# A ternary feed-forward's weights prepared beside the cross attention before it

### What does this kernel compute?

```python
def _L0_xattn_ref(hidden_states, memory_tokens, memory_mask):
    scores = jnp.einsum('bsd,bmd->bsm', hidden_states, memory_tokens) * scale
    scores = jnp.where(memory_mask[:, None, :], scores, neg_inf)
    attn = jax.nn.softmax(scores, axis=-1)
    readout = jnp.einsum('bsm,bmd->bsd', attn, memory_tokens)
    valid_b = jnp.any(memory_mask, axis=-1)
    return jnp.where(valid_b[:, None, None], readout, jnp.zeros_like(readout))

# in _L0_ffn_ref
def _rmsnorm(x):
    return x * jax.lax.rsqrt(jnp.mean(x * x, axis=-1, keepdims=True) + RMS_EPS)
def _act_quant(x):
    scale = 127.0 / jnp.clip(jnp.max(jnp.abs(x), axis=-1, keepdims=True), EPS)
    q = jnp.round(jnp.clip(x * scale, -128.0, 127.0)) / scale
    return x + jax.lax.stop_gradient(q - x)
def _weight_quant(w):
    scale = 1.0 / jnp.clip(jnp.mean(jnp.abs(w)), EPS)
    q = jnp.round(jnp.clip(w * scale, -1.0, 1.0)) / scale
    return w + jax.lax.stop_gradient(q - w)
def _bitlinear(x, w):
    return jnp.einsum('bsi,oi->bso', _act_quant(_rmsnorm(x)), _weight_quant(w))
# gate, up: 512 -> 2048; down: 2048 -> 512
return _bitlinear(jax.nn.silu(_bitlinear(x, w_gate)) * _bitlinear(x, w_up), w_down)

x = x + _L0_xattn_ref(_layernorm(x), ctx_2048, mask)
x = x + _L0_ffn_ref(_layernorm(x), w_gate, w_up, w_down)
x = x + _L1_xattn_ref(_layernorm(x), ...)
x = x + _L1_ffn_ref(_layernorm(x), ...)      # 12 experts, the two best of each token
```

### Which lines change?

- The weights of gate and up become ternary inside the first stage. Each matrix has its own mean (steps 5, 9 and 13). Rounding moves to VectorE, in place in float32; ScalarE then writes the sign of (rounded - magic) as bfloat16, which replaces subtract and clip. The down matrix is rounded and signed inside the first steps of the second stage.
- The row norm of the attention, (x - mean) * rstd, moves from VectorE to ScalarE, with the bias -mean * rstd made by GpSimd.
- The largest magnitude of a centred row comes from a GpSimd subtraction and one VectorE pass, in place of a maximum, a minimum and 16-column work.
- The factors of batches 0 to 3 are made in five pieces within the first stage, and those of batches 4 to 15 in the second stage. Mean and variance come from the aggregate instruction.
- The mask of an empty row is an extra column of the scores. The first stage is unrolled. The splits of the attention's weights on GpSimd move to two in each of steps 2 and 3.
- The two rows of a token lie next to each other in `yrows`, so that the read back is one run of 4 KB.

```diff
+def all_steps(lag, step):
+    for t in range(B + lag):
+        step(lambda k: Batch(None, t - k) if 0 <= t - k < B else None, t)

+        def finish_scales(link, batches, piece):
+            g = nc.gpsimd
+            hi, a, b = (t[:, batches] for t in (xmax, u16[0], u16[1]))
+            r, v, sq, half = rstd[:, batches], var[:, batches], t16[2][:, batches], root[:, batches]
+            if piece == 0:
+                link(g.tensor_scalar(vare[:, batches], v, LN_EPS, None, ALU.add))
+                link(g.tensor_tensor(r, vare[:, batches], half, ALU.pow))
+                link(g.tensor_tensor(sq, r, r, ALU.mult))
...
+        def round_weights(n):
+            m, c = divmod(n, WN)
+            s = slice(c * WCH, (c + 1) * WCH)
+            nc.vector.tensor_scalar(raw[m][:, s], raw[m][:, s], winv[:, m:m + 1], MAGIC, ALU.mult, ALU.add)\
+                .then_inc(w_rounded, 1)
+
+        def sign(act, n):
+            m, c = divmod(n, WN)
+            s = slice(c * WCH, (c + 1) * WCH)
+            act.wait_ge(w_rounded, n + 1)
+            nc.scalar.activation(tern[m][:].rearrange("p k f -> p (k f)")[:, s], raw[m][:, s], ACT.Sign,
+                                 bias=unmagic[:, 0:1]).then_inc(w_signed, 1)
...
+            MEAN = {WN * m + WN + 1: m for m in range(3)}
+            ROUND = {7 + n: n for n in range(2 * WN)}
+            SIGN = {9: 0, 11: 1, 13: 2, 14: 3, 15: 4, 16: 5, 17: 6, 18: 7}
+            SCALES = {8: 0, 9: 1, 10: 2, 11: 3, 14: 4}
             @block.sync
+                    if t < 3 * WN:
+                        load_weights(t)
             @block.scalar
+                    if b := at(1):
+                        act.wait_ge(p1_rstd, b.at(2, 2))
+                        wait(act, p1_xT, b.at(1, -1))
+                        nc.scalar.activation(xn[b.p], b.of(x), ACT.Identity, bias=nb[b.p][:, 0:1],
+                                             scale=rs[b.p][:, 0:1]).then_inc(p1_xn, 1)
...
-                for m in range(3):
-                    act.wait_ge(w_inv, 1)
-                    for c in range(WN):
-                        s = slice(c * WCH, (c + 1) * WCH)
-                        nc.scalar.activation(raw[m][:, s], raw[m][:, s], ACT.Copy, bias=MAGIC,
-                                             scale=winv[:, m:m + 1]).then_inc(w_rounded, 1)
+                    if 1 <= t <= 3 * WN:
+                        magnitude(t - 1)
+                    if t in SIGN:
...
+                        sign(act, SIGN[t])
             @block.gpsimd
+                        nc.gpsimd.tensor_scalar(nb[b.p][:], mv[b.p][:, 0:1], rs[b.p][:, 0:1], -1.0, ALU.mult, ALU.mult)\
                             .then_inc(p1_rstd, 1)
+                    if b := at(3):
+                        pool.wait_ge(p1_done, b.at(1, 1))
+                        wait(pool, p1_ends, b.at(1, -1))
+                        nc.gpsimd.tensor_tensor(xc[b.p], b.of(x), bc(b.col(mean), [P, D]), ALU.subtract)\
+                            .then_inc(p1_centred, 1)
+                    if t in SCALES:
...
+                        finish_scales(link, first, piece)
             @block.vector
-                        nc.vector.tensor_scalar(xn[b.p], b.of(x), mv[b.p][:, 0:1], rs[b.p][:, 0:1],
-                                                ALU.subtract, ALU.mult).then_inc(p1_xn, 1)
...
-                        l4(nc.vector.tensor_tensor(rz[b.p][:], rz[b.p][:], b.col(valid), ALU.mult))
...
-                        nc.vector.tensor_copy(ve[b.p][:], st[b.p][:, 0:1])
...
-                        nc.vector.bn_stats(b.of(stats), b.of(x))
-                        nc.vector.tensor_reduce(b.col(xmax), b.of(x), AX, ALU.max)
-                        nc.vector.tensor_reduce(b.col(xmin), b.of(x), AX, ALU.min).then_inc(p1_done, 1)
+                        l4(nc.vector.bn_stats(b.of(stats), b.of(x)))
+                        nc.vector.bn_aggr(mv_all[:, :, b.off], b.of(stats)).then_inc(p1_done, 1)
...
+                    if b := at(4):
+                        dve.wait_ge(p1_centred, b.at(1, 1))
+                        nc.vector.tensor_reduce(b.col(xmax), xc[b.p], AX, ALU.max, apply_absolute_value=True)\
+                            .then_inc(p1_ends, 1)
+                    if t in ROUND:
+                        dve.wait_ge(w_mean, 2 * (ROUND[t] // WN) + 2)
+                        round_weights(ROUND[t])
# second stage: GpSimd
-                        if b.i is None and b.off < 4:
-                            split(b.off)
+                        if b.i is None and b.off == 0:
+                            for piece in range(4):
+                                finish_scales(pool_chain(pool), second, piece)
+                            finish_scales(pool_chain(pool), second, 4).then_inc(late_scales, 1)
+                        if b.i is None and b.off in (2, 3):
+                            pool.wait_ge(w_signed, 3 * WN)
+                            split(2 * b.off - 4)
+                            split(2 * b.off - 3)
# second stage: ScalarE
+                        if b.i is None and b.off < 2:
+                            sign(act, 2 * WN + 2 * b.off)
+                            sign(act, 2 * WN + 2 * b.off + 1)
# second stage: VectorE
+                    if (b := at(0)) and b.i is None and b.off == 0:
+                        for n in range(2 * WN, 3 * WN):
+                            round_weights(n)
# the read back at the end
-                    sp.dma_start(yg[b % NY], yrows[0:TOPK * B * P, :].rearrange("(s b p) d -> b p s d", s=TOPK, p=P)[b])\
+                    sp.dma_start(yg[b % NY], yrows[0:TOPK * B * P, :].rearrange("(b p s) d -> b p s d", s=TOPK, p=P)[b])\
                         .then_inc(y_back[b % NY], 16)
```

More of the change, by code:

```diff
@@ L32 @@
 EARLY = 12
+FIRST = 4
 ET = EH // P
@@ L156, in build, with pool_chain @@
         xmax = sb("xmax", [P, B])
-        xmin = sb("xmin", [P, B])
+        pool_link = sem("pool_link")
+        chained = Link(None, pool_link)
+        def pool_chain(pool):
+            chained.eng = pool
+            return chained
         def finish_stats(link, batches):
@@ L177, in finish_rstd @@
             return nc.gpsimd.tensor_tensor(rstd[:, batches], vare[:, batches], root[:, batches], ALU.pow)
+        def finish_scales(link, batches, piece):
[6 more added lines that the diff above has]
+                link(g.tensor_tensor(sq, r, r, ALU.mult))
+            elif piece == 1:
+                link(g.tensor_tensor(a, sq, v, ALU.mult))
+                link(g.tensor_scalar(a, a, RMS_EPS, None, ALU.add))
+                link(g.tensor_tensor(b, a, half, ALU.pow))
+                link(g.tensor_tensor(r, r, b, ALU.mult))
+            elif piece == 2:
+                link(g.tensor_tensor(hi, hi, r, ALU.mult))
+                link(g.tensor_scalar(hi, hi, Q_EPS, None, ALU.max))
+                link(g.tensor_tensor(a, hi, half, ALU.pow))
+            elif piece == 3:
+                link(g.tensor_tensor(a, a, a, ALU.mult))
+                link(g.tensor_tensor(a, a, r, ALU.mult))
+                link(g.tensor_scalar(qs[:, batches], a, 127.0, None, ALU.mult))
+                link(g.tensor_scalar(hi, hi, 1.0 / 127.0, None, ALU.mult))
+            else:
+                link(g.tensor_scalar(c1[:, batches], hi, wmean[:, 0:1], None, ALU.mult))
+                link(g.tensor_scalar(c2[:, batches], hi, wmean[:, 1:2], None, ALU.mult))
+                link(g.tensor_tensor(c2sq[:, batches], c2[:, batches], c2[:, batches], ALU.mult))
+                return g.tensor_scalar(c2sq[:, batches], c2sq[:, batches], 1.0 / F, None, ALU.mult)
         early, late = slice(0, EARLY), slice(EARLY, B)
+        first, second = slice(0, FIRST), slice(FIRST, B)
         attn_w = sb("attn_w", [P, 4, 2, KT, D], F16)
@@ L233, in build @@
         u16 = [sb(f"u16_{i}", [P, B], F32, tern_at) for i in range(2)]
+        winv = sb("winv", [P, 3], F32, tern_at)
+        unmagic = sb("unmagic", [P, 1], F32, tern_at)
+        w_rounded, w_signed = sem("w_rounded"), sem("w_signed")
+        shared_sems = len(used_sems)
         ffn_at = ExitStack()
@@ L237, in build @@
         raw.append(attn_w[:].rearrange("p m s k n -> p (m s k n)").bitcast(F32))
-        raw_loaded = [sem(f"raw_loaded{i}") for i in range(3)]
+        raw_loaded = [[sem(f"raw_loaded{i}_{c}") for c in range(WN)] for i in range(3)]
         w_srcs = [wg_in.rearrange("(k p) f -> p k f", p=P), wu_in.rearrange("(k p) f -> p k f", p=P),
@@ L257, in build @@
             rs = [sb(f"rs{i}", [P, 1], F32, part) for i in range(2)]
+            nb = [sb(f"nb{i}", [P, 1], F32, part) for i in range(2)]
             xn = [lnx[:], xh[:].rearrange("p j d -> p (j d)").bitcast(F32)]
@@ L260, in build @@
                    xTp[:].rearrange("p j k t -> p (j k t)").bitcast(F32).rearrange("p (k t) -> p k t", k=KT)]
-            sm = [sb(f"sm{i}", [P, P], F32, part) for i in range(2)]
+            sm = [sb(f"sm{i}", [P, P + 1], F32, part) for i in range(2)]
```

(137 more changed lines are left out.)

79 lines of the change are left out of this document (21 added, 58 removed).

### What did one profiled run look like?

The page is one execution under the profiler, slowest core; times in us unless marked ns, Lnnn a source line. Parts: engine busy times, 40 slices in busy tenths (PEclk is TensorE's granted clock), DMA queues, the critical chain, the costliest instruction groups (busy, mean ns, idle before and its releaser), DMA issues. The chain is left out here.

```text
span 1115.2 us, 25897 instructions
## 1 busy us (share of the span) xinstructions
PE 904.7 (81%) x8688; PEld 563.7 (51%) x8712; DVE 843.8 (76%) x1649; ACT 723.8 (65%) x1270; POOL 521.8 (47%) x569
## 2 busy tenths in 40 slices
PE   4661488999986899999999999999999999724820
PEld 3341133444442466666666666666666666414610
DVE  6999589888882588788787878887788879745536
ACT  2567465676672588877887878788778878602610
POOL 1005453000015655855685577558655854414740
PEclk9886689999998999999999999999999999955965
DMA  8960220000003710001101010111011000044669
GB/s 319 378 206 10 76 76 1 0 0 0 0 1 110 259 34 26 28 29 43 35 14 40 33 42 12 40 33 42 12 40 33 31 14 22 11 143 147 212 232 363
DMA packets 56495, 87.69 MB, mean 79 GB/s; under 512 B 5104, under 2 KB 27632, under 8 KB 55408
## 3 DMA queue, kind: packets, MB, share of 16 engines
q1 hardware_dynamic: 50288, 70.09, 18.4%
q0 software_dynamic: 3840, 12.59, 3.4%
q10 hardware_dynamic: 2304, 4.20, 1.0%
HBM read 59.06 MB, written 27.79 MB: 78 GB/s over the span
## 5 line engine op out<-in xcount | busy, mean ns | idle before, releaser
L948 POOL TENSOR_TENSOR sm<-sm,mx 128x512 f32<-128x512 f32 x128 | 138.1, 1100 | 100.7 <-DVE mx L1144 94.8
L1022 ACT ACTIVATE pT<-bank 128x512 f32<-128x512 f32 x256 | 139.0, 599 | 31.4 <-PE bank L1276 31.4
L1017 ACT ACTIVATE sm<-sm 128x512 f32<-128x512 f32 x256 | 151.0, 641 | 11.1 <-POOL sm L948 10.9
L1276 PE MATMUL bank<-ident_f,sm 128*128 128x128 f32 x1024 | 137.2, 274 | 3.2 <-ACT sm L1017 2.7
L1276 PEld LDWEIGHTS bank<-ident_f,sm 128*128 128x128 f32 x1024 | 116.2, 141 | 25.7 <-ACT sm L1017 7.6
L1139 DVE TENSOR_TENSOR sm<-bank,amask 128x512 f32<-128x512 f32 x128 | 82.4, 685 | 34.9 <-PE bank L1266 33.8
L1151 DVE TENSOR_REDUCE mx<-bank 128x4 f32<-128x512 f32 x128 | 82.2, 684 | 16.1 <-PE bank L1266 16.1
L599 POOL TENSOR_TENSOR rr<-sc,root 128x1 f32<-128x1 f32 x16 | 8.9, 553 | 173.2 <-DVE sc L689 173.2
L1289 PE MATMUL bank<-pT,vaug 128*32 128x128 f32 x2048 | 82.5, 279 | 0.0
L1155 DVE TENSOR_TENSOR sm<-bank,mx 128x512 f32<-128x512 f32 x128 | 81.8, 681 | 0.0
L219 PE MATMUL bank<-attn_w,xTp 128*128 128x512 f16 x192 | 73.5, 383 | 10.0 <-ACT qkf L1033 7.3
(11 more groups left out here) (289 smaller groups left out, 2347.2 us busy)
## 6 DMA issues: line engine op xcount, KB each, us to landing
yrows<-oad SPq DMA_DIRECT2D x32, 256.0 KB, 3.4
attn_w<-yrows SPq DMA_DIRECT2D x16, 512.0 KB, 9.8
w_raw<-experts_dram SPq DMA_DIRECT2D x16, 288.0 KB, 2.9
wsplit<-w_two SPq DMA_DIRECT2D x16, 288.0 KB, 2.1
w_all<-wsplit SPq DMA_DIRECT2D x2, 2304.0 KB, 12.2
x<-x_dram SPq DMA_DIRECT2D x16, 256.0 KB, 6.5
ctxT<-ctxT_dram SPq DMA_DIRECT2D x16, 256.0 KB, 6.5
ctxn<-ctx_dram SPq DMA_DIRECT2D x16, 256.0 KB, 5.7
```

Source lines behind the costliest of these rows:

```text
L948: nc.gpsimd.tensor_tensor(sm4[n % 4][:], sm4[n % 4][:], bc(mx4[n % 4][:].rearrange("p (h a) -> p h a", a=1), [P, 4, P]), ALU.subtract).the ...
L1017: nc.scalar.activation(sm4[n % 4][:], sm4[n % 4][:], ACT.Exp).then_inc(exp_done, 1)
L1022: nc.scalar.activation(pT[n % 4][:].rearrange("p h q -> p (h q)"), bank[BP[n % 2]][:], ACT.Copy)\
L1276: ins = nc.tensor.transpose(bank[BP[n % 2]][:, j * P:(j + 1) * P], sm4[n % 4][:, j, :], ident_f[:])
```

### How fast was the old version?

| | |
|---|---|
| time, median of 3 runs | 1118.49 us (1117.42 to 1118.54) |
| the profiled execution | 1116.97 us, span 1115.2 us |
| granted TensorE clock, mean | 0.923 |
| TensorE busy | 904.7 us, 81% |
| VectorE busy | 843.8 us, 76% |
| ScalarE busy | 723.8 us, 65% |
| GpSimd busy | 521.8 us, 47% |
| DMA | 87.69 MB, mean 79 GB/s |
| last update of x in the first stage | 93.04 us |
| first VectorE work of the second stage | 125.20 us |
| first wait for rows read back at the end | 1079.2 us |

### What was predicted before the run?

VectorE was taken to pace the attention, loads close behind, and the 30 us after it to lie wholly on the path. Sum: 1118.5 - 24 + 3 - 1 = 1096.5 us; predicted 1096, range 1086 to 1107.

### What happened to the run time?

The kernel now needs 2.5% less time.

| | before | after |
|---|---|---|
| time, median of 6 runs each | 1117.45 us | 1090.47 us (1087.29 to 1091.32) |
| ratio, with 95% interval | | 0.9753 (0.9743 to 0.9762) |
| the profiled execution | 1116.97 us, span 1115.2 | 1090.66 us, span 1088.8 |
| last attention update of x starts | 93.04 | 92.58 |
| second stage starts (VectorE) | 125.20 | 96.45 |

The kernel is 27.0 us faster. The last six rows place it in the two profiled executions: the lead is 28.8 us when the second stage starts, 26.6 at its end, 24.4 when the routing starts, 24.6 when the read back starts and 26.4 at the last addition.

A forecast was written before the change was run, and what follows sets the result against it.

The forecast's parts named there:

- The cause: Between attention and ternary feed-forward: 30 us, 95 to 125 us, lie wholly on the path; the change removes nearly all.
- The length of the attention: First stage: three engines at 70 to 74 us; attention ends near 101 instead of 95, second stage starts there, minus 24 us.
- Moving the norm: Attention: VectorE loses a norm pass of 0.54 us per batch; ScalarE gains 16 norms at 0.6 us.
- The rounding pass: Attention, on VectorE: eight rounding passes added, about 1.24 us each.
- What the second stage gives back: Third matrix: four roundings (5.0 us) fit VectorE's 5.06 us wait; four signs (7.6 us) delay silu, counted 3 us.
- The end: Last 36 us: yrows read back in 4 KB runs, bytes unchanged, DMA share already 0.94; minus 1 us.
- The other side: First stage: norm and softmax queue behind magnitudes and signs; twenty steps of about 6.8 us, kernel 1130; slower 0.05.

### Why was the prediction right?

1090.47 us lies within 1086 to 1107, 5.5 us below the 1096 forecast as the likeliest. Point by point:

**The cause was read rightly.** The prediction said that the 30 us between the attention and the ternary feed-forward lie wholly on the path, and that the change takes nearly all of them away. Measured, the second stage starts 3.9 us behind the start of the last attention update, for 32.2 before, and 28.8 us earlier in the kernel: this is the gain. The gap had two causes side by side, and both had to go. With all twelve roundings and signs put back behind the attention the kernel took 1105.50 us, with only the factors of the 16 batches put back there 1102.29, with both 1105.22: either one alone brings back 12 to 15 of the 27 us. With both put back, taking only the factors out of the gap gains nothing (1105.50), and taking only the weights out gains 3 us. The kernel with both put back is not the kernel before. It keeps the cheaper forms (sign in place of subtract and clip, mean and variance from the aggregate, an absolute maximum of centred rows) and is 12 us faster than before: its last attention update starts at 87.38 us for 93.04, and its second stage 28.0 us behind that for 32.2. Which of these forms is worth how much was not run.

**The length of the attention was mis-sized.** This is the term that failed. The prediction took 101 us for the end of the first stage, "longer than now", because three engines with 70 to 74 us of work would not fill every step, and so 24 us of gain where 28.8 were measured. The stage ended at 96.1, with the last update at 92.58 for 93.04 before. VectorE had more work than the prediction gave it (75.5 us for 69, and its own terms add up to 68), the other two what it said (ScalarE 70.3 for 71, DMA 0.78 in both). What was missing is that VectorE, which lost about 1.3 us per batch and got 1.7 us in each of eight steps, kept setting most steps, while the work added to ScalarE and GpSimd fell into their idle time. From 38.18 to 54.47 us a step took 5.4 us, 5.2 to 5.3 of them VectorE's, for 5.2 before. With roundings and signs put behind the attention the last update started 6.8 us earlier, and the shortest steps took 3.8 us. That is not the 11 to 13 us that eight roundings would give if VectorE set every step: without them other steps took up to 6.3 us.

**Moving the norm is worth nothing that can be measured.** With the norm back on VectorE the kernel took 1090.97 us, the same. The usual step was 0.5 us longer then, but two long steps were gone. Those two (6.95 and 6.67 us) came where the norm stood on ScalarE behind a weight pass and the granted clock fell to 0.50, so that the eight score matmuls took 2.07 us for 1.16; with the norm on VectorE a step at 0.50 took 5.85 us like its neighbours. What each of the two causes is worth was not separated.

**The rounding pass was mis-sized too,** 1.24 us for 1.68 beside the attention, 3.5 us over eight passes; it was 1.28 in the second stage, where no GpSimd subtraction ran beside it.

**What the second stage gives back.** The prediction took 3 us for the signs of the third matrix there. From its start to its last statistics that stage took 219.8 us before and 222.0 after. Three other kernels with the third matrix in it took 218.5 to 220.1, and three without 217.9 to 220.3, so the 2.2 us are within the spread of this stage, and the cost is not shown to differ from nothing. The alternative is dear: with the third matrix alone put back to the end of the first stage the kernel took 1100.88 us. So about 9 of the 27 us come from the third matrix being made where TensorE already works.

**The end.** The prediction took 1 us for the 4 KB runs; from the first issue to the last addition they save 1.5 us in the traces (31.0 for 32.5 with 2 KB runs and all else kept). In the time of the whole this can't be seen: 1090.90 us with 2 KB runs.

**What it had not in its sum:** 2.2 us in the third stage, which the change doesn't touch (below). The terms as measured in the two traces are 28.8 - 2.2 (second stage) - 2.2 (third) + 0.1 (experts) + 1.9 (the end) = 26.4 us, which is what the spans differ by.

**The other side,** that every norm and softmax would queue behind magnitudes and signs until a step takes 6.8 us, did not come: two steps of twenty took as long, and in both the lower clock had a part, which that rival did not name. No table load stood between signs and exponentials; of the first 130 us one, at 0.82 us, lies ahead of them and one, at 98.83, in the second stage.

### What carries over to other kernels?

When a gap between two stages holds several chains on different engines, ask of each one alone how late it would let the next stage start. A change that takes out only the longest gains the distance to the second: here 3 us for the weights alone, nothing for the factors alone, 15 for both. Work from a gap is cheap beside another stage as long as it goes to engines that don't set that stage's step, and at the start of the next stage, where an engine waits for the first matmuls (four roundings of 4.9 us in a wait of 5.06). A link of the chain that moves to a less busy engine can still come to stand behind long passes there. Then look at steps at both levels of the clock: where it stood behind one and the clock was low, a step of 5.4 us became one of 6.7.

### What did the runs show of the hardware?

**GpSimd beside VectorE.** With 16 columns, an addition of a constant took 2.25 us while VectorE rounded 128 x 2048 floats and 0.28 us while it was quiet, a power 4.70 and 2.94 us. Thus a chain that takes 14.3 us alone took 23.7, and in the kernel before, beside the clips and with more instructions in it, 29. In the kernel with weights and factors behind the attention:

```profile
90.82 9.64 DVE L297 TENSOR_SCALAR raw<-raw,winv 128x2048 f32<-128x2048 f32 x8
99.40 1.14 POOL L201 TENSOR_TENSOR t<-rstd 128x16 f32<-128x16 f32 x1
100.62 1.12 POOL L203 TENSOR_TENSOR u<-t,mv_all 128x16 f32<-128x16 f32 x1
101.82 2.28 POOL L204 TENSOR_SCALAR u<-u 128x16 f32<-128x16 f32 x1
```

Eight roundings in 9.64 us make one every 1.2 us, and GpSimd's instructions end 1.2 us (100.54, 101.74) or twice that (104.10) apart. The Trainium skill, "SBUF — State Buffer", section "Who interferes with whom", has VectorE in its two-port modes, which it lists for tensor_scalar, take ports that GpSimd shares, and says that whoever issues first holds them for the whole instruction while the other is blocked; the trace agrees, as each small instruction ends about when a rounding does.

VectorE paid as well where GpSimd subtracted full rows. In the kernel after each of the eight roundings beside the attention started during such a subtraction of 1.04 us, and they took 1.68 us in the mean for 1.28. Those that started 0.3 to 0.4 us behind the subtraction took 1.71 to 1.79 us and those at 0.6 to 0.7 took 1.46 to 1.50, so that each ended 2.1 us behind the start of the subtraction. The first of them:

```profile
41.02 1.04 POOL L458 TENSOR_TENSOR xc<-x,mv_all 128x512 f32<-128x512 f32 x1
41.43 1.72 DVE L297 TENSOR_SCALAR raw<-raw,winv 128x2048 f32<-128x2048 f32 x1
```

**A pause of TensorE in an untouched stage.** The third stage is 2.2 us longer after the change. Up to its thirteenth batch the lead is constant at 26.19 us (896.84 and 870.65 us for that batch's statistics), and at the next one it is 24.07. The timeline of the kernel after shows it:

```profile
878.68 0.38 PE L262 MATMUL bank<-attn_w,xTp 128*128 128x512 f16 x1 [2.16 <-issue]
```

The matmul waited for nothing that the profile shows. Such a wait of 2.1 to 2.4 us stands once, in that stage and before a matmul of that line, in all seven kernels with the changed first stage, and nowhere from 300 to 1010 us in the kernel before. Packets of the instruction queues move within the 6 us around it, but so they do at the same place in the kernel before, where nothing waits. An instruction block that comes late because the first stage's code has another length would fit, but no run isolates it, and the cause stays open. The Trainium skill, "Runtime: NRT & Kernel Launch", section "Instruction fetch mechanics", has instructions come in blocks of 16 KiB and calls the cost of a boundary "mostly hidden"; if this is such a boundary, 2.2 us of it were not.

**Larger runs at a busy DMA.** Windows of 20 us that start 9 us behind the first issue of the read back, with the DMA engines busy throughout and stores of x among the traffic: the kernel after (4 KB runs), the same with 2 KB runs, and the kernel before (2 KB). The last figure is GB/s.

```profile
1063.70:1083.70 20.00, 0.00 (x0) 0.00 (x0) 14.79 (x22) 0.00 (x0) 0.00 (x0) 0.50 1.03 410
1061.80:1081.80 20.00, 0.00 (x0) 0.00 (x0) 13.59 (x21) 0.00 (x0) 0.00 (x0) 0.50 1.05 402
1088.20:1108.20 20.00, 0.00 (x0) 0.00 (x0) 13.43 (x20) 0.00 (x0) 0.00 (x0) 0.50 1.04 395
```

Three more kernels with 4 KB runs moved 410 to 414 GB/s in the same stretch.
